# A two-chunk pre-norm block on eight cores: weights read from plain matrices, LayerNorm sums partly added on the vector engine, small extra matmuls in the second LayerNorm

## The diff under test

Three edits. The weights come as plain transposed matrices, and each transfer of the same 1 MB is now a strided read: for w, w1 and w2 eight runs of 512 floats for each partition, for h1, h2 and w3 thirty-two runs of 128 floats. In LayerNorm 1 the first seven tiles of x and of x squared are added up on the vector engine in bf16, and a sum takes four matmuls in place of sixteen; for chunk 1 these adds are placed in the w3 stage of chunk 0. In LayerNorm 2 twelve 128-column matmuls, whose results are not read, are placed behind the variance, the reciprocal root and its cast.

```diff
--- before.py
+++ after.py
@@ -48,12 +48,12 @@
     nc = bass.Bass("TRN2", target_bir_lowering=False)
 
     xT = nc.dram_tensor("xT", [1024, TPC], F32, kind="ExternalInput").ap()
-    wT = nc.dram_tensor("wT", [2, P, 4096], F32, kind="ExternalInput").ap()
-    w1T = nc.dram_tensor("w1T", [8, P, 4096], F32, kind="ExternalInput").ap()
-    w2T = nc.dram_tensor("w2T", [8, P, 4096], F32, kind="ExternalInput").ap()
-    h1T = nc.dram_tensor("h1T", [32, P, 4096], F32, kind="ExternalInput").ap()
-    h2T = nc.dram_tensor("h2T", [32, P, 4096], F32, kind="ExternalInput").ap()
-    w3T = nc.dram_tensor("w3T", [8, P, 4096], F32, kind="ExternalInput").ap()
+    wT = nc.dram_tensor("wT", [1024, 1024], F32, kind="ExternalInput").ap()
+    w1T = nc.dram_tensor("w1T", [1024, 4096], F32, kind="ExternalInput").ap()
+    w2T = nc.dram_tensor("w2T", [1024, 4096], F32, kind="ExternalInput").ap()
+    h1T = nc.dram_tensor("h1T", [4096, 4096], F32, kind="ExternalInput").ap()
+    h2T = nc.dram_tensor("h2T", [4096, 4096], F32, kind="ExternalInput").ap()
+    w3T = nc.dram_tensor("w3T", [4096, 1024], F32, kind="ExternalInput").ap()
     s1c = nc.dram_tensor("s1c", [P, 32], F32, kind="ExternalInput").ap()
     s2c = nc.dram_tensor("s2c", [P, 32], F32, kind="ExternalInput").ap()
     sh1c = nc.dram_tensor("sh1c", [P, 32], F32, kind="ExternalInput").ap()
@@ -147,10 +147,12 @@
         dma_planned = [0]
 
         def enqueue_wdma(dram, n_i, ncols, og):
-            def mk(q, dram=dram, og=og):
+            def mk(q, dram=dram, n_i=n_i, ncols=ncols, og=og):
                 def fn(e):
-                    dst = wb[:, q * 4096: q * 4096 + 4096]
-                    return e.dma_start(out=dst, in_=dram[og])
+                    dst = wb[:, q * 4096: q * 4096 + n_i * ncols].rearrange(
+                        "p (a c) -> p a c", c=ncols)
+                    src = dram.rearrange("(a p) o -> p a o", p=P)[:, :, og * ncols:(og + 1) * ncols]
+                    return e.dma_start(out=dst, in_=src)
                 return fn
             idx = len(dma_fns)
             dma_fns.append(mk)
@@ -218,10 +220,23 @@
         stat_msq = stat[:, C:2 * C]
         stat_r = stat[:, 2 * C:3 * C]
 
+        def emit_acc_add(acc_ap, src_tile, i, waits):
+            if i == 0:
+                def f(e, a=acc_ap, s=src_tile):
+                    return e.tensor_copy(a, s)
+            else:
+                def f(e, a=acc_ap, s=src_tile):
+                    return e.tensor_add(a, a, s)
+            return plan.add("vector", f, waits=waits, inc=s_ve)
+
         def ln_phase(x_ready, war_xbf_x2, war_xn, war_tmp, war_ha,
                      pool=(0, 1, 2, 3), make_xn=True, precast=None):
+            aS_evt = aSS_evt = None
             if precast is not None:
-                xbf_evt, x2_evt = precast
+                if len(precast) == 4:
+                    xbf_evt, x2_evt, aS_evt, aSS_evt = precast
+                else:
+                    xbf_evt, x2_evt = precast
             else:
                 xbf_evt = [None] * ND
                 x2_evt = [None] * ND
@@ -230,22 +245,56 @@
                         return e.tensor_copy(vre(XBF, i), x_t(i))
                     xbf_evt[i] = plan.add("vector", fc,
                                           waits=x_ready(i) + [war_xbf_x2], inc=s_ve)
+                    if not make_xn and i < ND - 1:
+                        aS_evt = emit_acc_add(vre(XN, 1), vre(XBF, i), i,
+                                              [xbf_evt[i], war_xn, aS_evt])
                 for i in range(ND):
                     def fs(e, i=i):
                         return e.activation(vre(X2, i), x_t(i), AF.Square)
                     x2_evt[i] = plan.add("scalar", fs,
                                          waits=x_ready(i) + [war_xbf_x2], inc=s_sc)
-
-            kS, freeS = psum_acquire(pool)
-            evS = mm_group(kS, [ones_sb[:, 0:P]] * ND,
-                           lambda i, h: vre_h(XBF, i, h),
-                           first_waits=[freeS, consts_evt],
-                           per_i_waits=lambda i: [xbf_evt[i]])
-            kSS, freeSS = psum_acquire(pool)
-            evSS = mm_group(kSS, [ones_sb[:, 0:P]] * ND,
-                            lambda i, h: vre_h(X2, i, h),
-                            first_waits=[freeSS, consts_evt],
-                            per_i_waits=lambda i: [x2_evt[i]])
+                    if not make_xn and i < ND - 1:
+                        aSS_evt = emit_acc_add(vre(XN, 2), vre(X2, i), i,
+                                               [x2_evt[i], war_xn, aSS_evt])
+
+            if not make_xn and aS_evt is not None:
+                def stats_group(k, acc_ap, t7_off, a_evt, t7_evt, free_evt):
+                    last = None
+                    for hh in range(2):
+                        w1_ = [free_evt, consts_evt, a_evt] if hh == 0 else []
+                        def fa(e, k=k, hh=hh, a=acc_ap):
+                            return e.matmul(ps[k][:, hh * 512:(hh + 1) * 512],
+                                            ones_sb[:, 0:P],
+                                            a[:, hh * 512:(hh + 1) * 512],
+                                            start=True, stop=False)
+                        plan.add("tensor", fa, waits=w1_)
+                        w2_ = [t7_evt] if hh == 0 else []
+                        def fb(e, k=k, hh=hh, t7_off=t7_off):
+                            return e.matmul(ps[k][:, hh * 512:(hh + 1) * 512],
+                                            ones_sb[:, 0:P],
+                                            vre_h(t7_off, ND - 1, hh),
+                                            start=False, stop=True)
+                        if hh == 1:
+                            last = plan.add("tensor", fb, waits=w2_, inc=s_pe)
+                        else:
+                            plan.add("tensor", fb, waits=w2_)
+                    return last
+
+                kS, freeS = psum_acquire(pool)
+                evS = stats_group(kS, vre(XN, 1), XBF, aS_evt, xbf_evt[ND - 1], freeS)
+                kSS, freeSS = psum_acquire(pool)
+                evSS = stats_group(kSS, vre(XN, 2), X2, aSS_evt, x2_evt[ND - 1], freeSS)
+            else:
+                kS, freeS = psum_acquire(pool)
+                evS = mm_group(kS, [ones_sb[:, 0:P]] * ND,
+                               lambda i, h: vre_h(XBF, i, h),
+                               first_waits=[freeS, consts_evt],
+                               per_i_waits=lambda i: [xbf_evt[i]])
+                kSS, freeSS = psum_acquire(pool)
+                evSS = mm_group(kSS, [ones_sb[:, 0:P]] * ND,
+                                lambda i, h: vre_h(X2, i, h),
+                                first_waits=[freeSS, consts_evt],
+                                per_i_waits=lambda i: [x2_evt[i]])
 
             m_ap, msq_ap, r_ap = stat_m, stat_msq, stat_r
             mbf_ap = vre(HA, 0)
@@ -286,8 +335,17 @@
             emit_subs(range(n_pre, ND))
             if not make_xn:
                 return sub_evt, rstd_evt, ev_msq
+            def warm(gate, n=4, kS=None):
+                for _ in range(n):
+                    def fd(e, kS=kS):
+                        return e.matmul(ps[kS][:, 0:128], ones_sb[:, 0:P],
+                                        ones_sb[:, 0:P], start=True, stop=True)
+                    plan.add("tensor", fd, waits=[gate])
+            warm(ev_var, kS=kS)
+            warm(rstd_evt, kS=kS)
             rbf_evt = plan.add("vector", lambda e: e.tensor_copy(rbf_ap, r_ap),
                                 waits=[rstd_evt], inc=s_ve)
+            warm(rbf_evt, kS=kS)
             xn_evt = [None] * ND
             for i in range(ND):
                 def fmul(e, i=i):
@@ -320,7 +378,8 @@
                 pre_cast = None
             else:
                 xl_evt = next_pre["xl"]
-                pre_cast = (next_pre["xbf"], next_pre["x2"])
+                pre_cast = (next_pre["xbf"], next_pre["x2"],
+                            next_pre["accS"], next_pre["accSS"])
                 next_pre = None
 
             attn_dma = [enqueue_wdma(wT, ND, 512, og) for og in range(2)]
@@ -533,7 +592,7 @@
             ex_evt = [None, None]
             if cidx + 1 < NCH:
                 next_pre = {"xl": [None] * ND, "xbf": [None] * ND,
-                            "x2": [None] * ND}
+                            "x2": [None] * ND, "accS": None, "accSS": None}
                 c1e = (cidx + 1) * C
                 for t_, dst_ in ((6, stat_m), (7, stat_msq)):
                     def fex(e, t_=t_, dst_=dst_, c1e=c1e):
@@ -586,6 +645,15 @@
                     next_pre["x2"][o] = plan.add(
                         "scalar", fs3,
                         waits=src_rdy + [ln2_stats_end], inc=s_sc)
+                    if o < ND - 1:
+                        next_pre["accS"] = emit_acc_add(
+                            vre(XN, 1), vre(XBF, o), o,
+                            [next_pre["xbf"][o], next_pre["accS"],
```

(27 more changed lines are left out.)

## The computation

```python
# x: (8, 2048, 1024); W: 1024x1024; w1, w2: 4096x1024; h1, h2: 4096x4096; w3: 1024x4096
def attn(x):   # linear layer, then a cumulative sum within each row of 1024 features
    h = jnp.einsum('bsh,oh->bso', x, W) + bias
    return block_cumsum(h, 1024)
def tlin(x, w, s): return jnp.einsum('bsi,oi->bso', x, w) * s
def ffn(x):
    h = silu(tlin(x, w1, s1)) * tlin(x, w2, s2)
    h = gelu(tlin(h, h1, sh1))
    h = gelu(tlin(h, h2, sh2))
    return tlin(h, w3, s3)
x = x + attn(layernorm(x))
x = x + ffn(layernorm(x))
```

## Where the time went without the edit

| What | Value |
|---|---|
| time, median of 2 (lowest to highest) | 2620.85 us (2617.03 to 2624.66) |
| time of the profiled execution | 2614.92 us |
| its span (slowest core) | 2613.3 us |
| spans of the eight cores | 2610.2 to 2613.3 us |
| granted TensorE clock, mean of each core | 0.996 to 0.997 |
| busy PE / ACT / DVE / POOL | 2539.1 / 286.4 / 211.6 / 95.3 us |
| PE share of the chain that ended last | 96% |
| HBM read over the span | 387.06 MB |

### Profiler output for the unedited kernel

How to read it: one execution, slowest core, us unless ns; L and a number is a source line. 1 busy time by engine, 2 the same in 40 slices (tenths; PEclk the granted TensorE clock), 3 DMA queues, 4 the chain that set the end, 5 groups by cost and what they waited for, 6 DMA issues and landing times.

```text
span 2613.3 us, 25489 instructions; the slowest of 8 cores (2610.2 to 2613.3 us)
## 1 busy us (share of the span) xinstructions
PE 2539.1 (97%) x11708; PEld 1146.0 (44%) x11708; DVE 211.6 (8%) x222; ACT 286.4 (11%) x258; POOL 95.3 (4%) x184
## 2 busy tenths in 40 slices
PE   2899999999999999999998999999999999999999
PEld 0344444444444444444443444444444444444444
DVE  2611100000000000000154111000000000000000
ACT  2311110000000000000032111000000000000000
POOL 0000000000000000000000000000000000000000
PEclk9999999999999999999999999999999999999999
DMA  6145444444444444445742345444444444444452
GB/s 131 33 65 82 80 81 81 81 71 75 81 77 72 78 81 74 72 80 97 153 106 49 65 80 88 75 81 77 70 79 81 73 72 81 81 72 74 81 93 69
DMA packets 32073, 208.34 MB, mean 80 GB/s; under 512 B 4576, under 2 KB 4576, under 8 KB 8928
## 3 DMA queue, kind: packets, MB, share of 16 engines
q0 software_dynamic: 25920, 188.76, 42.6%
q1 hardware_dynamic: 4608, 16.78, 2.0%
q10 hardware_dynamic: 1440, 1.19, 0.2%
HBM read 387.06 MB, written 8.39 MB: 151 GB/s over the span
## 4 chain that ended last, share of the span: by engine, by line
PE 96%; DMA 1%; DVE 1%; ACT 0%; ACTq 0%; issue 0%; DVEq 0%
PE ps L193 96%; DMA bias_sb<-biasc 1%; DVE u_sb L269 1%; ACTq L202 0%; PE ps L385 0%; PE ps L396 0%; DVE stat L367 0%; DVE stat L255 0%; DVE stat L275 0%; ACT v_sb L374 0%; DVE v_sb L261 0%; ACT stat L281 0%; ACT stat L284 0%; DVE v_sb L294 0%; DVE v_sb L289 0%
## 5 line engine op out<-in xcount | busy, mean ns | idle before, releaser
L193 PE MATMUL ps<-v_sb,wb 128*128 128x512 bf16 x6144 | 1330.9, 380 | 12.9 <-DVE v_sb L294 12.9
L193 PE MATMUL ps<-u_sb,wb 128*128 128x512 bf16 x5376 | 1168.6, 380 | 0.1
L193 PEld LDWEIGHTS ps<-v_sb,wb 128*128 128x128 bf16 x6144 | 601.9, 98 | 741.5 <-issue 19.2
L193 PEld LDWEIGHTS ps<-u_sb,wb 128*128 128x128 bf16 x5376 | 525.9, 98 | 639.9 <-issue 11.2
L557 DVE SCALAR_TENSOR_TENSOR x_sb<-ps,s_sb,x_sb 128x1024 f32<-128x1024 f32 x16 | 20.5, 1282 | 1890.0 <-PE ps L193 1890.0
L525 ACT ACTIVATE u_sb<-ps,sh_sb 128x1024 bf16<-128x1024 f32 x64 | 71.2, 1113 | 812.8 <-PE ps L193 812.8
L505 ACT ACTIVATE v_sb<-ps,sh_sb 128x1024 bf16<-128x1024 f32 x64 | 71.2, 1113 | 784.8 <-PE ps L193 784.7
L480 DVE SCALAR_TENSOR_TENSOR u_sb<-ps,s_sb,v_sb 128x1024 bf16<-128x1024 f32 x64 | 82.2, 1284 | 359.1 <-PE ps L193 359.1
L473 ACT ACTIVATE v_sb<-ps,s_sb 128x1024 bf16<-128x1024 f32 x64 | 71.3, 1113 | 356.8 <-PE ps L193 356.7
L193 PE MATMUL ps<-v_sb,ones_sb 128*128 128x512 bf16 x128 | 29.6, 392 | 47.5 <-DMA bias_sb<-biasc 47.5
L153 POOL DMA_DIRECT2D wb<-h2T x64 | 33.8, 528 | 850.3 <-PE ps L193 850.3
(11 more groups left out here) (31 smaller groups left out, 111.5 us busy)
## 6 DMA issues: line engine op xcount, KB each, us to landing
wb<-h1T POOLq DMA_DIRECT2D x64, 1024.0 KB, 9.6
wb<-h2T POOLq DMA_DIRECT2D x64, 1024.0 KB, 9.6
wb<-w1T POOLq DMA_DIRECT2D x16, 1024.0 KB, 10.4
wb<-w2T POOLq DMA_DIRECT2D x16, 1024.0 KB, 15.8
wb<-w3T POOLq DMA_DIRECT2D x16, 1024.0 KB, 10.2
x_sb<-xT SPq DMA_DIRECT2D x16, 512.0 KB, 5.8
outT<-x_sb SPq DMA_DIRECT2D x16, 512.0 KB, 8.0
wb<-wT POOLq DMA_DIRECT2D x4, 1024.0 KB, 14.7
```

Source lines behind the costliest of these rows:

```text
L193: return e.matmul(out, lhs, rhs, start=st, stop=sp)
```

## Measured

About level: a run takes 0.42% less time than it did.

The change makes the kernel slightly faster. Its median is 2609.22 us over 19 runs, that of the kernel before 2617.34 us over 18 runs taken beside them, and the ratio is 0.9958 with a 95% interval from 0.9946 to 0.9970: about 11 us less. In some executions of every kernel the cores of one half of the chip, or of both, ran at a lower clock and took longer; the ratios here leave these out, so they can differ from the quotient of two medians.

The account below looks back on a forecast made before the run. The prediction took TensorE to bound the kernel. From 2621 us it added 25 us for waits in the w3 stage of chunk 0 and took off 6 us for the sums: 2640 us, range 2605 to 3070.

Parts of the forecast that it names:

- The sign: Whole kernel: 2640 us, slower than 2621; chance 0.05 of faster by over 2%, 0.51 within 2%, 0.44 slower by over 2%.
- the start was taken as fixed: Start of chunk 0: only the sums ahead of the mean were forecast to shrink, from 4.99 us to about 1.3.
- the h stages keep TensorE's pace: h1 and h2: a strided transfer takes 8 to 12 us, DMA engines about 80% busy, TensorE's 13.81 us pace holds.
- The w3 stage of chunk 0: Its loop of about 13 us per tile becomes 17 to 20 us; TensorE waits 15 to 30 us, booked as 25.
- The sums: LayerNorm 1, ahead of the mean: 12 of 16 matmuls go, saving together 6 us, of which 2.6 in chunk 1.
- The small matmuls: LayerNorm 2: they run in waits and bring nothing, since the granted clock is nearly full already.
- The strongest rival, descriptor writing: GpSimd, strided transfers: up to 16.9 us each, adding 446 us, 3065 us in all; slower by over 2% had chance 0.44.

## Looking back

### Why the prediction was wrong

**The sign.** The forecast was 2640 us, 19 us slower; the kernel became about 11 us faster. The measured 2609 us lies inside the stated range of 2605 to 3070 us, but that is luck: nothing that the forecast named led below 2615. The main cause is the order in which the first transfers land. The last constant, which holds TensorE's first matmul, landed at 47 us before and at 28 us after, the last x tile at the same moments, and the cores reached the first product of the w1/w2 stage at 98.0 to 104.1 us in place of 117.1 to 120.1, 17.5 us earlier on average. With the strided weights alone the ratio was 0.9954, that of the whole change; with nothing but the first four weight transfers held back until the constants had landed it was 0.9898.

**The step that failed: the start was taken as fixed.** The forecast counted the sums at the start as 4.99 us that become 1.3 us, and left the 47.50 us ahead of them alone, although the profile of the kernel before put the whole of that wait down to a constant's transfer. Of the strided reads only the cost in the steady stages was weighed. At the start a weight packet took 675 ns before and 113 ns after, while the mean of the whole run is 687 and 50 ns. An x tile took a median of 29.1 us to land and the last constant 38.5 us; after the change they took 12.9 and 22.3 us. The last weights landed at nearly the same time (41.0 and 43.5 us after issue). The Trainium skill, "DMA: Bandwidth & Descriptors", section "Queues, rings and completion order", says that each engine takes turns among the queues that have work, a packet at a time. The trace agrees that the queues take turns: shorter weight packets let the other queues' next turn come sooner. Whether the packet of that page is a packet of the profile no run here shows.

An estimate from the traces bears the turns out. In the first 60 us each engine had 72 packets of constants (12 ns each before, 14 after), 72 of x tiles (226 and 214 ns), and 36 of weights before (675 ns) or 260 after (113 ns). With one packet from each queue in turn, the last constant is through after 36 x (675 + 226 + 12) + 36 x (226 + 12) ns = 41 us before, after 72 x (113 + 214 + 14) ns = 25 us after the change, and after 72 x (212 + 12) ns = 16 us with the weights held back. It landed at 47, 28 and 22 us, each some 3 to 6 us later than the estimate, which leaves out the issuing. The first and the third figure are simply all the work of the queues concerned, in any order; the second speaks for turns, since the weights ahead of everything would have put it at 46 us by the same sums. Any equal number of packets to a turn gives the same sums.

**Right: the h stages keep TensorE's pace.** The forecast was 8 to 12 us for a strided transfer and DMA engines about 80% busy. Between 500 and 900 us the share of the slowest core's engines went from 0.45 to 0.88, so a transfer takes 0.88 x 13.81 = 12.2 us, just over the forecast, or 47 ns for each of its 257 packets on an engine, where 54 ns was the limit and 32 ns the price taken from the constants' queue. That price had little to stand on: it came from a share printed as 0.2%, and all from 0.15 to 0.25% makes it 14 to 49 ns. The pace of 13.81 us held.

**Missed: a small margin breaks now and then.** With 12.2 us out of 13.81 there is little to catch up with. At the change from w1 and w2 to h1 two slots at a time come free, and on the slowest core after, the transfers issued from 327 us on landed 22 to 31 us after issue, where before they took 9 to 11 us. This delay was not worked off: one issued at 410.46 us took 44.39 us to land, and TensorE waited for it:

```profile
PE ps L195 <- DMA wb<-h1T: 3.7, 1, 3.7
```

The stage lost 5.6 us on that core. Besides the wait of 3.7 us there is a lower clock behind it: over the next 12.5 us the granted clock was 0.86 of full speed, where it had been 1.00, which is about another 1.8 us. Other cores lost between 0 and 1.5 us. With h1, h2 and w3 strided alone the cores lost 0 to 10.8 us there. Why the delay grows on some cores and shrinks on others is open.

**The w3 stage of chunk 0: the largest term, 25 us, and it measured 2.9 us.** The forecast was a loop of 17 to 20 us for each tile, because two adds come in and store and load slow down, and 15 to 30 us of waits. On the slowest core the loop took (1313.53 - 1216.67) / 6 = 16.1 us, where before it had taken 14.3 by the same count, not the 13 of the forecast. Over all eight cores the mean went from 14.7 to 15.2 us only. The two adds take 1.3 us, but they did not simply lengthen the loop: with the sums alone changed it has them too and took 14.4 us, since the vector engine waited 11.2 us in place of 12.8 for store and load. Why is open. Nor did store and load slow down as forecast beside DMA engines twice as busy: with all three edits that wait was 11.8 us on average over the cores, 12.9 on the slowest. The two PSUM tiles took up nearly all that was left. On the slowest core TensorE waited once for a scaling in this stage (what waited, releaser, us in total, times, longest):

```profile
PE ps L195 <- DVE x_sb L616: 1.0, 1, 1.0
```

The stretch from the first scaling to the mean, 100.2 us on seven of the eight cores before, was 99.8 us on five cores after, 103.1 us on the slowest and 106.5 us at most; no core waited more than 3.3 us for a scaling.

**The sums: right count, hardly a gain.** Twelve of sixteen matmuls did go, and 6 us were booked for it. But six adds and a copy for x squared, 5.1 us in all, stand ahead of the mean on the vector engine. With the sums alone changed the first mean started 5.71 us after the last x tile's cast, against 5.47 before. In chunk 1 the mean came 0.5 us sooner, of 2.6 booked. The kernel took 2614.2 and 2614.4 us, the lowest that the kernel before reached (2614.2), in two runs, too few for a ratio. The forecast subtracted matmuls and never put the adds into the same chain.

**The small matmuls: nothing, but for another reason.** The forecast held the clock to be nearly full. In the 10 us from the first normalized tile of LayerNorm 2 in chunk 1 the granted clock was 0.74 of full speed, that is a mix of the 1.2 and the 2.4 GHz level, before (1390 to 1400 us) and after (1376 to 1386 us) alike. From that tile to the first product it took 9.99 us before and 10.03 us after. No run had these matmuls alone.

**The strongest rival, descriptor writing** (GpSimd's own time for a strided transfer), was priced at up to 16.9 us for each, 446 us in all. GpSimd took 1.68 us for 4096 runs and 0.53 us for 128: (1.68 - 0.53) / 3968 = 0.29 ns a run. Nearly all of the 0.53 us was fixed.

### What to carry to other kernels

When transfers change their shape, look first at the stretch in which transfers from several queues run together, and ask for each who gets through sooner; the first matmul may hang on the smallest of them. Large prefetches that nobody needs yet are best issued behind the small loads that everybody waits for: one wait made this kernel 1.0% faster (two runs, interval 0.5 to 1.5%), where the whole change gave 0.4%. Work moved from TensorE to another engine has to be put into that engine's order before its gain is booked.

### What the runs showed of the hardware

- Eight constants, 136 KB together, took until 46.5 to 47.5 us to land beside tiled 1 MB weight transfers, until 27 to 33 us with the first weights in 1 KB runs, and until 20 to 22 us with the weights held back. The x tiles were in flight all three times.
- A run of 256 B (512 B read and cast) costs an engine about 47 ns; 32 times as many runs for the same megabyte doubled the engines' busy share in h1 and h2, 0.45 to 0.88. At the start a weight packet of 1 KB took 113 ns, one of 8 KB 675 ns.
- Beside strided weights the store of an x tile took less time and the load more (8.0 and 4.0 us before, 5.3 and 7.2 us after, in the w3 stage of chunk 0), with a sum that hardly moved; with h1, h2 and w3 strided alone it was 8.1 and 7.5 us, on the slowest core. The cause is open.
- The granted clock of the first matmul groups behind LayerNorm 1 differs with no rule that the runs show: 0.79 in the kernel before (66 to 74 us), 1.00 after (46 to 52 us) and 1.00 with the sums alone (66 to 74 us).
